# Row stage with guest: the order of the SyncE queue, stores and the next x first, the 35 loads of a tile last

## Chip, cores and metric

The kernel runs on one core of one Trainium2 chip. The metric is device microseconds of one execution; lower is better. A profiled execution gives the trace that is read here. Engines are named as in the profile: PE is TensorE, DVE is VectorE, ACT is ScalarE, POOL is GpSimd, SP is SyncE, whose queue issues every DMA of this stage.

## What is computed

Two image blocks in a row on x (8 images, 96 channels, 48 x 48). Only the first one is touched here:

```
x_proj = x_flat @ W_in; x_2d = silu(depthwise_conv3x3(x_ssm) + conv_b)
for each row of 48 pixels:  B, C, d = x_row @ W_sB, x_row @ W_sC, softplus(x_row @ W_sd + b_sd)
    h = exp(d_t * A) * h + d_t * B_t * x_t;   y_t = h . C_t      (forward and reversed)
the same along columns; then merge, gate, project
```

The second block has the same kind of scan along the whole image, a normalisation and a residual sum.

## The kernel before

The kernel is a chain of stages: row scan with the projection of the first block as a guest in it (`bidir_block` with `project`, class `Projection`), column scan (`bidir_block` without it), merge, projection of the second block, its scan, norm. The change is in the SP program of `bidir_block`, and its moved lines run only, or in another order only, where there is a guest, which is the row stage. The column stage has LEAD = 0 and no guest.

A tile is 8 rows of one image: 6 tiles an image, 48 in all. The state has 16 entries for each of 8 rows, so 128 partitions, and the 192 channels go in two halves of 96. PE, ACT and DVE walk in steps of one half. I call the two steps of a tile the even and the odd step. In every step 12 fills run: 6 decay fills (line 864) and 6 drive fills (line 870) go from PE into two PSUM banks and are emptied by ACT (lines 944 and 947), so PE and ACT alternate. DVE then scans forward (line 986) and backward (line 992). PE reduces the scanned states with C (line 884), backward ones between fills 1 to 5, forward ones between fills 6 to 8, one step and two steps later. ACT copies the sums into `y_sb` (line 927) at fills 1 and 8 of the step two later, and SP stores them (lines 812 and 813).

The guest is the projection of the tile that lies three tiles ahead. In the even step ACT cuts x into three shifted copies (line 584) at fills 0, 1 and 2, and PE convolves them in groups of three taps, six matmuls of its trace each (line 529), from fill 3 on. ACT also computes softplus, and DVE and ACT split values into three bf16 parts of a record (lines 631, 636, 641, 660, 667, 669, 673). The record goes to DRAM (line 513), xact and C go there too (lines 503 to 508), and the record comes back three tiles later as the operands of the fills.

Each engine runs its program in order, and so does SP. In one SP step of number g, before the change, it does:

- for tile g - 3: wait for `c_built`, load `c_raw` (line 783), wait for the record's store, wait for the fills of tile g - 5, and issue 34 loads: 6 of `dt_rows`, 12 of `u_rows`, 16 of `b_diag` (lines 792, 796, 799);
- load x of tile g, after `x_cut` says that tile g - 1 has been cut (line 499);
- store xact and C of tile g - 1, after `x_cm_done` and `c_copied` (lines 503 to 508);
- store the record of tile g - 2, after `rec_done` (line 513);
- store y of tile g - 6 with 6 DMAs, after `y_copied` (line 812).

`y_sb` has two buffers, so ACT, before it overwrites one in an even step, waits until the stores of the tile two before have landed (lines 951 to 953, the copy at 927):

```
if o_place % 2 == 0 and since(o_trip, 1):
    act.wait_ge(y_stored[o_place // 2], 16 * SETS * DIRS * o_trip)
copy_y(o_q, o_place, d)
```

This wait stands at fill 1 of the even step, between the first and the second of the three cuts of x. PE waits for the loads of a tile at the start of its even step (line 895). PE, ACT and DVE run a hardware loop whose trip is four steps, two tiles, after two unrolled trips; SP's trip is six tiles.

Of the kernel before, what the change touches and what calls it, by code (L numbers as in the profile page):

```python
# [32 lines left out]
DI = 2 * CM  # L33
# [43 lines left out]
def pipeline(eng, body, per_trip, trips, depth):  # L77

    total = per_trip * trips
    for trip in range(PEELED):  # L80
        for place in range(per_trip):
            body(Stage(trip, place, per_trip, total))
    with eng.Fori(PEELED, trips) as trip:
        for place in range(per_trip):
            body(Stage(trip, place, per_trip, total))
    for n in range(depth):
        body(Stage(trips + n // per_trip, n % per_trip, per_trip, total))


def since(step, first):  # L90

    return not isinstance(step, int) or step >= first
# [583 lines left out]
def bidir_block(nc, ctx, tag, kind, a_log, consts, scratch, first_dir, operands, project=None):  # L676


    def sb(name, shape, dtype=F32):
        return ctx.enter_context(nc.sbuf_tensor(f"{tag}_{name}", shape, dtype))  # L680
# [6 lines left out]
    DIRS = 2  # L687
# [4 lines left out]
    SETS = STEPS // 16  # L692
# [14 lines left out]
    y_sb = [[sb(f"y_sb{i}_{d}", [128, SETS, DI]) for d in range(DIRS)] for i in range(2)]  # L707
# [17 lines left out]
    y_copied = [sem(f"y_copied{d}") for d in range(2)]  # L725
    y_stored = [sem(f"y_stored{i}") for i in range(2)]
    if project:
        guest = Projection(nc, ctx, tag + "_p", *project, consts, scratch, ahead[:].rearrange("p c t -> p (c t)"))
    else:
        guest = None  # L730
    LEAD = 3 if guest else 0
    HOST = 2 * LEAD

    def dt_base(par, half):
        return 32 * par + 64 * half
# [6 lines left out]
    def y_view(b, k, a):  # L742
        if kind == "row":
            return y_out.rearrange("(b k s a t) e -> b k a t s e", b=IMAGES, k=CHUNKS, s=SEQ, a=SETS)[b, k, a]
        return y_out.rearrange("(b a t k s) e -> b k a t s e", b=IMAGES, a=SETS, k=CHUNKS, s=SEQ)[b, k, a]

    def dt_view(b, k, part):
        return tokens(scratch["rec"], b, k)[:, :, part * REC:part * REC + DI]

    def u_view(b, k, part):  # L750
        return tokens(scratch["rec"], b, k)[:, :, part * REC + DI:part * REC + 2 * DI]

    def b_view(b, k, s, ts):
        return tokens(scratch["rec"], b, k)[:, :, PARTS * REC:][s, ts].rearrange("t (q n) -> q t n", q=NCOMBO)

    def c_view(b, k):
        return scratch["c_" + kind].rearrange("b k s n t -> b k (s n) t")[b, k]
# [10 lines left out]
    @block.sync  # L768
    def _(sp):
        sp.dma_start(spread_f[:], consts["spread"]).then_inc(c_loaded, 16)  # L770
        sp.dma_start(mask[:], consts["mask"]).then_inc(c_loaded, 16)
        for s in range(SEQ):
            sp.dma_start(a_exp[s * NS:(s + 1) * NS, :], a_log).then_inc(c_loaded, 16)
        if guest:
            guest.sync_start(sp)

        def step(s):
            if at := s.at(LEAD):
                i, k, b = at
                par, done = k % 2, loaded[k % 2]  # L780
                if since(i, 2):
                    sp.wait_ge(c_built, i - 1)
                sp.dma_start(c_raw[par][:], c_view(b, k)).then_inc(c_loads[par], 16)
                if guest:
                    sp.wait_ge(guest.rec_stored, 16 * (i + 1))
                if since(i, 2):
                    sp.wait_ge(filled, FILLS * (2 * i - 2))
                for half in range(2):
                    ts = slice(half * HALF, (half + 1) * HALF)
                    for part in range(PARTS):  # L790
                        at_ = dt_base(par, half) + part * SEQ
                        sp.dma_start(dt_rows[at_:at_ + SEQ], dt_view(b, k, part)[:, ts]).then_inc(done, 16)
                    for q, n_q, _ in B_COPIES:
                        for part in range(n_q):
                            at_ = U_BASE * half + (q + part) * SEQ
                            sp.dma_start(u_rows[par][at_:at_ + SEQ], u_view(b, k, part)[:, ts]).then_inc(done, 16)
                    for s_ in range(SEQ):
                        at_ = U_BASE * half + s_
                        sp.dma_start(b_diag[par][at_:at_ + NCOMBO * SEQ - SEQ + 1:SEQ, :, s_ * NS:(s_ + 1) * NS], b_view(b, k, s_, ts)).then_inc(done, 16)
            if guest:  # L800
                if at := s.at(0):
                    guest.sync_load(sp, *at)
                if at := s.at(1):
                    guest.sync_store_x(sp, *at)
                if at := s.at(2):
                    guest.sync_store_rec(sp, *at)
            if at := s.at(LEAD + 3):
                i, k, b = at
                for d in range(DIRS):
                    sp.wait_ge(y_copied[d], 2 * i + 2)  # L810
                    for a in range(SETS):
                        sp.dma_start(y_view(b, k, a)[:, :, (first_dir + d) * DI:(first_dir + d + 1) * DI],
                                     y_sb[k % 2][d][:, a, :]).then_inc(y_stored[k % 2], 16)

        pipeline(sp, step, CHUNKS, IMAGES, LEAD + 3)
        if guest:
            guest.sync_end(sp)
        for y in y_stored:
            sp.wait_ge(y, 16 * SETS * DIRS * (TILES // 2))
# [1161 lines left out]
```

## Time and profile before

| | |
|---|---|
| median of 3 runs | 7993.77 us (7992.25 to 7997.16) |
| the profiled execution itself | 8000.34 us, its span 7998.5 us |
| busy share of the span: PE, DVE, ACT | 73%, 77%, 58% |
| row stage | from the start to about 2703 us |

The views read are: the busy time of the engines in chosen stretches; the waits by line; the timeline of each engine, in which a row is start, length, engine, line, operation, tiles and, in brackets, the idle time ahead of it with what ended it; the DMA issues; one tile's instructions. The row stage is some third of the span, and only that third is looked at.

### The profile page before, as it was taken

To read this page: it belongs to the slowest core of one execution; us is meant where nothing else is said; L and a number is where in the kernel's file an instruction comes from. 1 tells how busy PE (TensorE), PEld (TensorE's weight loads), DVE (VectorE), ACT (ScalarE), POOL (GpSimd) and SP (SyncE) were. 2 spreads that over 40 slices of the span, in tenths; PEclk is the share of its full clock that TensorE was granted. 3 is DMA by queue.
4 is the path that set the end of the run, shared out by engine and by line. 5 is a ranking of instruction groups with operands and counts; after the bars stand their busy time and mean duration, and the time that the engine had idled before them with its cause. 6 is when DMAs were issued, how large, how long until landed. Compare 5 with 4: busy or idle time off the path is not lost. (4 is left out here: it accounts for less than half of the span.)

```text
span 7998.5 us, 178227 instructions
## 1 busy us (share of the span) xinstructions
PE 5845.8 (73%) x69896; PEld 3778.7 (47%) x69896; DVE 6150.1 (77%) x2272; ACT 4640.2 (58%) x6152; POOL 1905.3 (24%) x1025
## 2 busy tenths in 40 slices
PE   7877878878777466666666679989984555555587
PEld 5555555555555344444444445568871222222243
DVE  4887777888778799999999953323338999999754
ACT  5666666666666455555555521137765666666565
POOL 0000000000001288888888810001110000000001
PEclk7888888888888778787888889999996777777788
DMA  3333333333333233333333345523443333333354
GB/s 59 66 70 66 65 68 61 72 68 61 70 67 68 42 52 52 53 53 53 53 53 53 54 130 169 166 84 105 110 106 57 55 56 55 55 55 54 67 120 99
DMA packets 1156800, 584.36 MB, mean 73 GB/s; under 512 B 932336, under 2 KB 1109824, under 8 KB 1146880
## 3 DMA queue, kind: packets, MB, share of 16 engines
q1 hardware_dynamic: 1156096, 574.29, 36.3%
q8 instruction: 525, 8.60, 0.5%
q14 instruction: 179, 1.47, 0.1%
HBM read 363.16 MB, written 211.17 MB: 72 GB/s over the span
## 5 line engine op out<-in xcount | busy, mean ns | idle before, releaser
L835 POOL TENSOR_TENSOR c_diag<-col_c_raw,col_mask 128x96 f32<-128x96 f32 x192 | 1555.1, 8128 | 413.3 <-PE col_p_y L884 333.2
L986 DVE TENSOR_TENSOR_SCAN row_ahead<-row_decay,row_drive 128x4704 f32<-128x4704 f32 x96 | 956.1, 9960 | 144.1 <-ACT row_drive L947 144.1
L986 DVE TENSOR_TENSOR_SCAN col_ahead<-col_decay,col_drive 128x4704 f32<-128x4704 f32 x96 | 965.0, 10052 | 34.2 <-ACT col_drive L947 34.2
L1348 DVE TENSOR_TENSOR_SCAN seq_inputs<-seq_decay,seq_inputs 128x1568 f32<-128x1568 f32 x288 | 983.6, 3416 | 3.2
L992 DVE TENSOR_TENSOR_SCAN col_drive<-col_decay,col_drive 128x4704 f32<-128x4704 f32 x96 | 955.9, 9957 | 3.3
L992 DVE TENSOR_TENSOR_SCAN row_drive<-row_decay,row_drive 128x4704 f32<-128x4704 f32 x96 | 955.4, 9952 | 0.2
L947 ACT ACTIVATE col_drive<-col_p_fill 128x768 f32<-128x768 f32 x576 | 507.9, 924 | 567.7 <-PE col_p_fill L870 565.1
L529 PE MATMUL row_p_bank<-row_p_w_conv,row_p_x_var 96*128 96x192 f32 (+1 forms) x2592 | 651.6, 399 | 241.3 <-ACT row_p_x_var L584 218.8
L947 ACT ACTIVATE row_drive<-row_p_fill 128x768 f32<-128x768 f32 x576 | 526.5, 925 | 442.5 <-PE row_p_fill L870 436.6
L944 ACT ACTIVATE row_decay<-row_p_fill,row_neg_a 128x768 f32<-128x768 f32 x576 | 575.3, 1012 | 343.9 <-PE row_p_fill L864 335.2
L835 POOL TENSOR_TENSOR c_diag<-row_c_raw,row_mask 128x96 f32<-128x96 f32 x192 | 122.5, 669 | 2519.6 <-PE row_p_y L884 2432.5
L1287 ACT ACTIVATE seq_inputs<-seq_p_fill 128x768 f32<-128x768 f32 x576 | 528.2, 917 | 306.4 <-DVE seq_inputs L1348 158.8
L944 ACT ACTIVATE col_decay<-col_p_fill,col_neg_a 128x768 f32<-128x768 f32 x576 | 556.4, 1033 | 255.3 <-DVE col_drive L992 137.2
L884 PE MATMUL col_p_y<-col_ahead,c_diag 128*32 128x96 f32 x9216 | 457.9, 353 | 315.5 <-issue 171.1
L529 PEld LDWEIGHTS row_p_bank<-row_p_w_conv,row_p_x_var 96*128 96x128 f32 (+1 forms) x2592 | 509.8, 228 | 329.2 <-ACT row_p_x_var L584 237.4
L1290 ACT ACTIVATE seq_decay<-seq_decay 128x768 f32<-128x768 f32 x576 | 556.6, 966 | 181.9 <-DVE seq_decay L1329 172.9
L1184 PE MATMUL seq_p_fill<-u_rows,b_diag 48*128 48x96 bf16 x4608 | 242.2, 238 | 559.1 <-DVE seq_decay L1329 559.1
L1329 DVE TENSOR_TENSOR seq_decay<-seq_p_fill,seq_neg_a 128x768 f32<-128x768 f32 x576 | 520.9, 945 | 37.9 <-PE seq_p_fill L1178 25.2
L884 PE MATMUL col_p_y<-col_drive,c_diag 128*32 128x96 f32 x9216 | 459.0, 354 | 114.8 <-DVE col_drive L992 110.6
L884 PEld LDWEIGHTS col_p_y<-col_ahead,c_diag 128*32 128x32 f32 x9216 | 326.2, 136 | 374.1 <-issue 182.2
L1184 PEld LDWEIGHTS seq_p_fill<-u_rows,b_diag 48*128 48x128 bf16 x4608 | 140.2, 108 | 724.5 <-DVE seq_decay L1329 693.3
L884 PE MATMUL row_p_y<-row_ahead,c_diag 128*32 128x96 f32 x9216 | 456.0, 353 | 23.2 <-DVE row_ahead L986 12.1
(162 smaller groups left out, 9545.4 us busy)
## 6 DMA issues: line engine op xcount, KB each, us to landing
u_rows<-rec_dram SPq DMA_DIRECT2D x1152, 72.0 KB
merge_y_in<-y_dram SPq DMA_DIRECT2D x48, 1152.0 KB, 5.6
rec_dram<-row_p_rec SPq DMA_DIRECT2D x48, 972.0 KB, 5.4
dt_rows<-rec_dram SPq DMA_DIRECT2D x576, 72.0 KB
u_rows<-u_seq_dram SPq DMA_DIRECT2D x576, 72.0 KB
y_dram<-row_y_sb SPq DMA_DIRECT2D x288, 96.0 KB, 2.7
y_dram<-col_y_sb SPq DMA_DIRECT2D x288, 96.0 KB, 2.2
b_diag<-rec_dram SPq DMA_DIRECT2D x1536, 4.5 KB
```

What stands on the lines that cost most here:

```text
L529: mm = pe.matmul(self.bank[:, sub // 2, sub % 2 * 256:sub % 2 * 256 + DI], self.x_var[0:rows, dx, at:at + 128], self.w_conv[0:rows, tap, : ...
L835: c = pool.tensor_tensor(c_diag[k][:, j::4, j * SEQ:(j + 1) * SEQ], c_raw[k][:, j::4].unsqueeze(2).broadcast_to([128, STEPS // 4, SEQ]), m ...
L884: mm = pe.matmul(p_y[d][32 * col:32 * col + 32, one * HD:(one + 1) * HD], c_diag[par][:, t, :], state[:, :, 1 + t], start=(j == 0), stop=( ...
L944: act.activation(place_of(decay[h], group), pieces(p_fill[n % RING]), ACT.Exp, scale=neg_a[:, 0:1]).then_inc(decay_out, 1)
L947: act.activation(place_of(drive[h], group), pieces(p_fill[n % RING]), ACT.Copy).then_inc(drive_out, 1)
L986: dve.tensor_tensor_scan(flat(ahead[:]), flat(decay[h][:]), flat(drive[h][:]), 0.0, ALU.mult, ALU.add).then_inc(scanned[0], 1)
L992: dve.tensor_tensor_scan(flat(drive[h][:])[:, back], flat(decay[h][:])[:, back], flat(drive[h][:])[:, back], 0.0, ALU.mult, ALU.add).then_ ...
L1184: mm = pe.matmul(bank[:, half, t * HD:(t + 1) * HD], b_diag[par][k_rows, t0 + t, :], u_rows[par][k_rows, t0 + t, ch], start=True, stop=True)
L1287: act.activation(place_of(to, n), pieces(p_fill[n % RING]), ACT.Copy).then_inc(drive_out, 1)
L1290: act.activation(place_of(decay[h], n), place_of(decay[h], n), ACT.Exp).then_inc(decay_done, 1)
L1329: dve.tensor_tensor(dst, src, by, ALU.mult).then_inc(decay_out, 1)
L1348: v = dve.tensor_tensor_scan(tile, flat(decay[h][:, third * HD // 3:(third + 1) * HD // 3, :]), tile, 0.0, ALU.mult, ALU.add)
```

## The change

The SP step issues in another order. Nothing else changes: the same DMAs, the same waits, with the same counts.

```diff
         def step(s):
+            if guest:
+                if at := s.at(3):
+                    guest.sync_store_rec(sp, *at)
+                if at := s.at(2):
+                    guest.sync_store_x(sp, *at)
+                if at := s.at(0):
+                    guest.sync_load(sp, *at)
+            if at := s.at(LEAD + 3):
+                i, k, b = at
+                for d in range(DIRS):
+                    sp.wait_ge(y_copied[d], 2 * i + 2)
+                    for a in range(SETS):
+                        sp.dma_start(y_view(b, k, a)[:, :, (first_dir + d) * DI:(first_dir + d + 1) * DI],
+                                     y_sb[k % 2][d][:, a, :]).then_inc(y_stored[k % 2], 16)
             if at := s.at(LEAD):
...
-            if guest:
-                if at := s.at(0):
-                    guest.sync_load(sp, *at)
-                if at := s.at(1):
-                    guest.sync_store_x(sp, *at)
-                if at := s.at(2):
-                    guest.sync_store_rec(sp, *at)
-            if at := s.at(LEAD + 3):
-                i, k, b = at
-                for d in range(DIRS):
-                    sp.wait_ge(y_copied[d], 2 * i + 2)
-                    for a in range(SETS):
-                        sp.dma_start(y_view(b, k, a)[:, :, (first_dir + d) * DI:(first_dir + d + 1) * DI],
-                                     y_sb[k % 2][d][:, a, :]).then_inc(y_stored[k % 2], 16)
```

Step g now stores the record of tile g - 3, xact and C of tile g - 2, loads x of tile g, stores y of tile g - 6, and then issues the 35 loads (`c_raw` and the 34) of tile g - 3.

## Rows read from the trace of the kernel before

**Rows 1.** Stretches: two early tiles, the long steady part, 3 us after a cut.

```profile
core 0: us, PE busy (x) PEld busy (x) DVE busy (x) ACT busy (x) POOL busy (x), PEclk, DMA share, GB/s
151.01:252.62 101.61, 86.20 (x1165) 59.56 (x1162) 89.66 (x17) 69.63 (x95) 2.68 (x8) 0.87 0.36 65
259.68:2507.93 2248.25, 1799.57 (x23781) 1252.18 (x23781) 1803.27 (x328) 1435.91 (x1928) 55.09 (x164) 0.84 0.36 67
...
1251.00:1254.00 3.00, 3.00 (x18) 2.23 (x20) 3.00 (x1) 1.24 (x2) 0.00 (x0) 0.50 0.68 66
```

**Rows 2.** Waits, 259.68 to 2507.93: total us, times, longest.

```profile
PE row_p_bank L529 <- ACT row_p_x_var L584: 207.0, 42, 6.8
...
ACT row_y_sb L927 <- DMA y_dram<-row_y_sb: 136.6, 41, 5.3
```

**Rows 3.** Timeline of ACT, start of one even step.

```profile
1244.76 0.41 ACT L927 ACTIVATE row_y_sb<-row_p_y 128x288 f32<-128x288 f32 x1 [2.69 <-DMA y_dram<-row_y_sb]
...
1247.71 0.58 ACT L584 ACTIVATE row_p_x_var<-row_p_xp 96x480 f32<-96x480 f32 x1
```

**Rows 4.** Timeline of SP around the same step.

```profile
1237.22 5.82 SPq L812 DMA_DIRECT2D y_dram<-row_y_sb  x6
...
1244.25 1.26 SPq L792 DMA_DIRECT2D dt_rows<-rec_dram  x3
...
1261.47 7.84 SPq L799 DMA_DIRECT2D b_diag<-rec_dram  x8
1269.59 0.35 SPq L499 DMA_DIRECT2D row_p_xp<-in_x  x1
```

**Rows 5.** Timeline of PE in the same step.

```profile
1248.35 2.29 PE L529 MATMUL row_p_bank<-row_p_w_conv,row_p_x_var 96*128 96x192 f32 x6 [4.21 <-ACT row_p_x_var L584]
```

**Rows 6.** Timeline of PE, convolution groups, early and at the end.

```profile
155.75 1.24 PE L529 MATMUL row_p_bank<-row_p_w_conv,row_p_x_var 96*128 96x192 f32 x6 [1.37 <-ACT row_p_x_var L584]
...
205.02 2.29 PE L529 MATMUL row_p_bank<-row_p_w_conv,row_p_x_var 96*128 96x192 f32 x6 [1.56 <-ACT row_p_x_var L584]
...
211.86 1.24 PE L529 MATMUL row_p_bank<-row_p_w_conv,row_p_x_var 96*128 96x192 f32 x6
...
259.68 2.29 PE L529 MATMUL row_p_bank<-row_p_w_conv,row_p_x_var 96*128 96x192 f32 x6 [3.87 <-ACT row_p_x_var L584]
...
2507.93 2.29 PE L529 MATMUL row_p_bank<-row_p_w_conv,row_p_x_var 96*128 96x192 f32 x6 [5.25 <-ACT row_p_x_var L584]
```

**Rows 7.** Timeline of ACT, two early even steps.

```profile
198.61 0.99 ACT L944 ACTIVATE row_decay<-row_p_fill,row_neg_a 128x768 f32<-128x768 f32 x1
...
204.39 0.58 ACT L584 ACTIVATE row_p_x_var<-row_p_xp 96x480 f32<-96x480 f32 x1
...
256.09 0.41 ACT L927 ACTIVATE row_y_sb<-row_p_y 128x288 f32<-128x288 f32 x1 [2.18 <-DMA y_dram<-row_y_sb]
```

**Rows 8.** Timeline of DVE, end of an early even step.

```profile
220.79 1.41 DVE L660 TENSOR_TENSOR row_p_rest<-row_p_vals,row_p_rec 128x1200 f32<-128x1200 f32 x1 [0.72 <-ACT row_p_rec L631]
222.68 9.96 DVE L986 TENSOR_TENSOR_SCAN row_ahead<-row_decay,row_drive 128x4704 f32<-128x4704 f32 x1 [0.48 <-ACT row_drive L947]
```

**Rows 9.** Timeline of PE, run-in: first fill after the first loads.

```profile
71.83 12.37 PE L529 MATMUL row_p_bank<-row_p_w_conv,row_p_x_var 96*128 96x192 f32 x54 [3.10 <-ACT row_p_x_var L584]
...
96.64 0.82 PE L864 MATMUL row_p_fill<-dt_rows,row_spread 24*128 24x384 bf16 x4 [1.94 <-DMA b_diag<-rec_dram]
```

**Rows 10.** Timeline of SP, run-in: first and last of the first tile's loads.

```profile
71.45 1.07 SPq L792 DMA_DIRECT2D dt_rows<-rec_dram  x3
...
87.48 7.61 SPq L799 DMA_DIRECT2D b_diag<-rec_dram  x8
```

**Rows 11.** Timeline of DVE, run-out, first step without a convolution.

```profile
2562.55 0.76 DVE L667 SCALAR_TENSOR_TENSOR row_p_vals<-row_p_vals,row_p_mag 128x576 f32<-128x576 f32 x1 [0.70 <-ACT row_p_mag L626]
```

**Rows 12.** DMA issues, 259.68 to 2507.93: KB each, median us to landing.

```profile
y_dram<-row_y_sb SPq DMA_DIRECT2D x246, 96.0 KB, 2.8
```

**Rows 13.** Instructions on `b_diag`: duration ns min/median/max.

```profile
L799 SPq DMA_DIRECT2D b_diag<-rec_dram x657: 707/728/2387, 259.3 to 2507.4; - x165
```

## The prediction

> **What bounds the kernel now.** I read the stretches first. The change touches the row stage alone, and its steady part, from the convolution at 259.68 to that at 2507.93, is 42 even steps and 41 tile periods, (2507.93 - 259.68) / 41 = 54.84 us each [rows 6]. In it no engine is full: PE and DVE are both busy for 80% of 2248 us [rows 1]. So the stage is a loop of waits, and the view of the waits is next. ACT waited 41 times, 136.6 us in all, for a y store to land, and PE waited 42 times, 207.0 us, for the cut x [rows 2]. The timelines show that the second follows from the first. In one even step ACT stood 2.69 us until the y stores had landed, copied y at 1244.76, and ended the last cut at 1247.71 + 0.58 = 1248.29 [rows 3]; PE, idle for 4.21 us, began the convolution at 1248.35 [rows 5]. PE had been done with everything else since 1244.14. The reader is to see that ACT's wait is inside PE's.
>
> Why is the store late? SP issues it in order. In this step it issued the six y stores at 1237.22 to 1243.04, just ahead of ACT's need, and then c_raw and the 34 loads, 1244.25 to 1269.31 [rows 4]. By the program the y stores stand behind the record's store, which needs the last ACT work of the odd step; so they can never go out before the even step begins. Their landing takes only 2.8 us [rows 12].
>
> **What the change does.** From one set of loads to the next the queue held: x(g-1), xact and C(g-2), record(g-3), y(g-7). It now holds: record(g-3), xact and C(g-2), x(g), y(g-6). So x and y run a whole tile earlier relative to the loads, and record and xact keep their place. The price is that the loads stand behind x(g), which waits for the cut of tile g-1, and behind six more y issues.
>
> **Terms of the sum.**
>
> *The y wait.* y(g-6) goes out just after the cut in the even step of tile g-1 and is needed one tile later, some 35 us after it lands. The wait goes altogether. What that is worth the trace shows directly, since the first tiles have no earlier y to wait for: between 155.75 and 205.02 one period took 49.27 us, with the copies, fills, reductions and loads all there, and the next took 259.68 - 205.02 = 54.66, of which 2.18 was the first y wait [rows 6, 7], so 52.48 without it. The second holds the loop's turn that comes every two tiles, so the pair is a fair sample: 101.75 us, 50.88 a tile. Gain 54.84 - 50.88 = 3.96 a tile, times 42 even steps = 166 us. The waits alone are 136.6 + 2.18 = 138.8 [rows 2, 7]. The other 27 us is the clock: granted 0.87 in the early pair and 0.84 in the steady part [rows 1]. After PE's long idle the granted clock is 0.50, 1.2 of 2.4 GHz [rows 1], and a convolution group takes 2.29 us [rows 5], elsewhere 1.24 [rows 6]. In the early pair, with PE idle for 1.37 and 1.56, the first and the last of the six groups took 1.24, the four between them 2.29 [rows 6].
>
> The Trainium skill, TensorE: Matmul & The Clock Gate, section "What's actually happening", says that the slow clock is the default state and that activity releases it. By that rule the shorter wait gives back clock as well; the two granted clocks above agree in direction, and the extreme of it is the clock rival below.
>
> *The loads, later.* From the start of an even step (198.61) the last cut ends after 204.97 - 198.61 = 6.36 us [rows 7]. Then x 0.5, the y stores and c_raw 7.03 (1237.22 to 1244.25), the 34 loads 25.1 [rows 4], and 96.64 - 95.09 = 1.55 from the last issue to the PE that waited for it [rows 9, 10]: 40.5 us. They are needed at the next even step, 49.27 at the earliest. About 8 us stay. (Before, the loads' last issue ended 21 us after the cut, 1269.31 against 1248.29; now it is 33.) Cost zero, the cover being those 8 us; if it goes, each us more of issues costs a us a tile. c_raw is later by the same and its user, POOL, was busy for 55 of 2248 us [rows 1]: zero. x(g) and xact have more than half a tile in hand: zero. The six y issues take the same 5.8 us of SP as before.
>
> *Run-in.* The first tile's loads are on the path: PE waited for them, 96.64 [rows 9]. They began at 71.45 [rows 10]; they now stand behind x(3), which waits for the cut that PE saw at 71.83, so they begin at about 71.83 + 0.5 + 0.5 = 72.9. Cost 1.5 us, at most the whole 2 us that PE waited there once more; at least zero.
>
> *Run-out.* Two more y waits lie after 2507.93. DVE, which sets the pace there, lost 0.7 us by them [rows 11]. Gain 0.7.
>
> *Next late.* After the change PE still waits some 1.5 us for the cut, as in the early pair. DVE had idle times of 0.72 and 0.48 left in the even step there [rows 8], so a further 1.2 us could be won before DVE stands beside PE and ACT.
>
> Sum: -166 + 1.5 - 0.7 = -165. The profiled execution took 8000.34; its span is 7998.5, and it stands 6.6 us above the median. 8000.34 - 165 = 7835 for it, 7993.77 - 165 = **7828 us** for the median.
>
> **Rivals.**
>
> *One for one (7856).* Only the waited time comes back and the clock falls as deep as now: 138.8 + 0.7 - 1.5 = 138; 7994 - 138 = 7856. For it: four of six groups were slow in the early pair too. Against it: 50.88.
>
> *The clock stays up (7723).* No group after the cut runs at 1.2 GHz. Against the early pair this saves two groups a tile, 2 x 1.05, and some 0.4 in the fills between them (estimated by the same halving): 2.5 x 42 = 105 more; 7828 - 105 = 7723. Against it: with PE idle of 1.4 to 1.6 us the clock fell all the same, and DVE has only 1.2 us left [rows 8].
>
> *No change (7994).* The store's wait is hidden anyway, or another takes its place on ACT in full. For it: DVE and PE are both at 80%. Against: the 49.27. A rule speaks for this rival: The Trainium skill, DMA: Bandwidth & Descriptors, section "Issuing engines are not separate DMA queues", says that the sequencer's time to initiate a DMA is usually small relative to the DMA itself; by it, where a DMA stands in a queue would hardly matter, and the time would be 7994. Here the rows say the reverse: 25.1 us of issues against 2.8 to land. A wait replaced in part falls between 7870 and 7978.
>
> *Slower: the loads come too late (8538).* Place: PE's wait for the loads at the start of the even step. Then the period is the chain from the cut: 40.5 + 0.8 for the first fill = 41.3 plus whatever the issues take longer. It decides from a period of 54.84 on, so from 13.5 us more. The nearest price: a b_diag issue took 728 ns in the median and 2387 at the longest [rows 13]; all 16 at the longest add 26.5: period 67.8, 13 us a tile, times 42 = 544, so 8538. For it: y's bytes now go out right ahead of the loads. Against: the DMA engines are busy 0.36 of the time [rows 1] and long issues are rare.
>
> **Chances and range.** Forecast (7800 to 7850) 0.58; one for one (to 7870) 0.17; clock stays up 0.10; replaced in part 0.05; no change 0.06; slower 0.04. Changes below 0.2%, 16 us, can't be told from none. Faster 0.58 + 0.17 + 0.10 + 0.05 = 0.90, same 0.06, slower 0.04. The range takes in the forecast, the one-for-one case and half of the clock rival: 7780 to 7868, 0.58 + 0.17 + 0.05 = 0.80.
>
> **What would show it.** In the waits, ACT for y is gone and PE for the cut is 1.3 to 1.7 us a time; SP issues y a few us after the cut, and loads end about 39 us into the even step; PE waits for no load except in the run-in; the row period is 50 to 51.5 us; the column stage and all behind it keep their lengths. Wrong would be: a PE wait for b_diag or dt_rows in the steady part, a new ACT wait for any store, or a period above 54.

## The result, and the profile after

| | before | after |
|---|---|---|
| median of 3 runs | 7993.77 us (7992.25 to 7997.16) | 7754.73 us (7750.11 to 7759.33) |
| profiled execution | 8000.34 us, span 7998.5 | 7750.11 us, span 7748.3 |
| granted clock of it | 0.825 | 0.844 |

The ratio is 0.97, 95% interval 0.9678 to 0.9722: the kernel is faster by 239 us. Forecast were 165 (7828 us), with a range that ended at 7780; the time lies 25 us below it, between the forecast and the rival "the clock stays up" (7723).

Where the time came from. These are the stretches of the kernel after, one early period and the steady part, cut at the same convolutions as in [rows 1] (the columns are those of [rows 1]):

```profile
156.81:254.13 97.32, 81.66 (x1160) 56.38 (x1160) 90.21 (x17) 69.78 (x95) 4.51 (x8) 0.91 0.38 69
254.13:2268.86 2014.73, 1703.85 (x23780) 1180.09 (x23781) 1794.88 (x329) 1430.50 (x1928) 69.08 (x164) 0.90 0.40 74
```

The first line is two periods, 48.66 us a tile. The second is the 41 periods of the steady part: 2014.73 / 41 = 49.14 us a tile, against 54.84 [rows 6], and 233.5 us shorter in all. PE executed 23780 matmuls of the trace in it, before 23781 [rows 1], and was busy with them for 1703.85 us, before 1799.57: 95.7 us less for the same work, at a granted clock of 0.90 against 0.84. The rest of the 233.5 us, 137.8, is idle time.

The main waits of the same stretch (total us, times, longest):

```profile
DVE row_ahead L986 <- ACT row_drive L947: 119.7, 65, 2.9
...
PE row_p_bank L529 <- ACT row_p_x_var L584: 59.4, 41, 1.6
...
PE row_p_fill L864 <- issue: 53.2, 20, 3.3
...
DVE row_p_rest L660 <- ACT row_p_rec L631: 42.1, 21, 4.3
```

ACT's wait for the landing of y, 136.6 us in 41 times [rows 2], has gone from the list; no line for `b_diag`, `dt_rows` or another store took its place. PE's wait for the cut fell from 207.0 [rows 2] to 59.4, by 147.6 us.

SP's timeline around one even step shows the new order:

```profile
1130.55 0.45 SPq L513 DMA_DIRECT2D rec_dram<-row_p_rec  x1
...
1141.00 0.36 SPq L499 DMA_DIRECT2D row_p_xp<-in_x  x1
1141.66 4.58 SPq L790 DMA_DIRECT2D y_dram<-row_y_sb  x6
...
1147.15 1.22 SPq L806 DMA_DIRECT2D dt_rows<-rec_dram  x3
...
1164.50 7.97 SPq L813 DMA_DIRECT2D b_diag<-rec_dram  x8
1180.13 0.45 SPq L513 DMA_DIRECT2D rec_dram<-row_p_rec  x1
```

The record still goes first; x goes as soon as the cut is done, y just behind it, and the issuing of the loads ends at 1172.47. PE began the next even step at 1180.73, 8.3 us later. The last issue still has to land, 1.55 us in the prediction's working, so by that estimate some 6.7 us were left.

PE's timeline of the same kernel: the first fill of the run-in, the two early convolutions, and those of two steady steps:

```profile
98.24 0.82 PE L864 MATMUL row_p_fill<-dt_rows,row_spread 24*128 24x384 bf16 x4 [3.57 <-DMA b_diag<-rec_dram]
...
156.81 1.24 PE L529 MATMUL row_p_bank<-row_p_w_conv,row_p_x_var 96*128 96x192 f32 x6 [1.52 <-ACT row_p_x_var L584]
...
204.02 1.24 PE L529 MATMUL row_p_bank<-row_p_w_conv,row_p_x_var 96*128 96x192 f32 x6 [1.36 <-ACT row_p_x_var L584]
...
1140.90 1.24 PE L529 MATMUL row_p_bank<-row_p_w_conv,row_p_x_var 96*128 96x192 f32 x6 [1.58 <-ACT row_p_x_var L584]
...
1728.20 2.29 PE L529 MATMUL row_p_bank<-row_p_w_conv,row_p_x_var 96*128 96x192 f32 x6 [1.38 <-ACT row_p_x_var L584]
```

The reader is to compare the second and third line with the first two of [rows 6]. They are the same two tiles, with nearly the same idle time ahead (1.52 and 1.36 against 1.37 and 1.56), and neither had a wait for y ahead of its convolution. Before, four of their six groups were slow; after, none. Over all 42 even steps, of the first three groups after each cut (those whose six matmuls the timeline shows together, a group above 1.7 us being called slow), 89 of 118 were slow before and 21 of 124 after. The excess over 1.24 us adds up to 94.5 us before and 21.6 after, 73 of the 95.7 us. By lines, PE was busy in the steady part for 75.2 us less with the convolution (line 529: 555.4 before, 480.2 after), 8.5 less with the decay fills and 2.0 less with the drive fills. Another 10.5 us are in line 570 (129.5 before, 119.1 after), which stands in the odd step, far behind the groups; why it ran faster too stays open.

Outside the steady part: the run-in and the two early periods gave 259.68 - 254.13 = 5.6 us, the run-out, to the first DMA of the column stage, 3.8, all behind it 7.3, of which 0.9 in the column stage. With the 233.5 that is the 250.2 by which the two spans differ; the median moved by 239, since the profiled execution of before lies 6.6 us above its median and that of after 4.6 below.

**A correction to the description ahead of the prediction.** It says that the moved lines run in another order only where there is a guest. The y block has no such condition: it stands ahead of the loads in the column stage too. The column stage's first DMA and the first load of the merge, in the views of these two tiles, before:

```profile
L770 SPq DMA_DIRECT2D col_spread_f<-in_const_spread x1: 369/369/369, 2708.0 to 2708.0; - x1
...
L1452 SPq DMA_DIRECT2D merge_y_in<-y_dram x48: 383/384/1408, 4680.1 to 5239.3; - x48
```

and after:

```profile
L770 SPq DMA_DIRECT2D col_spread_f<-in_const_spread x1: 363/363/363, 2465.1 to 2465.1; - x1
...
L1452 SPq DMA_DIRECT2D merge_y_in<-y_dram x48: 383/384/443, 4436.3 to 4994.2; - x48
```

4680.1 - 2708.0 = 1972.1 us against 4436.3 - 2465.1 = 1971.2: 0.9 us less. In the kernels below that stretch took 1973.0 and 1971.6 us with the column stage's y stores in the old place (the first two) and 1973.0 and 1972.2 with them in the new one (the two with a spare copy). So the overlooked part made no difference that can be told.

### The profile page after: what moved, and what is told of

It reads as the page before. It is cut to its first block and busy times, and to the rows that moved or that the text cites. A ratio compares the mean times of both kernels' runs of the same rounds, so it can differ in the third digit from the quotient of the medians.

```text
span 7748.3 us, 178221 instructions
## 1 busy us (share of the span) xinstructions
PE 5734.6 (74%) x69896; PEld 3695.2 (48%) x69896; DVE 6143.8 (79%) x2272; ACT 4636.2 (60%) x6152; POOL 1925.0 (25%) x1025
## 5 line engine op out<-in xcount | busy, mean ns | idle before, releaser
L835 POOL TENSOR_TENSOR c_diag<-row_c_raw,row_mask 128x96 f32<-128x96 f32 x192 | 140.2, 761 | 2259.0 <-PE row_p_y L884 2168.3
L529 PE MATMUL row_p_bank<-row_p_w_conv,row_p_x_var 96*128 96x192 f32 (+1 forms) x2592 | 569.2, 360 | 95.3 <-ACT row_p_x_var L584 72.5
L529 PEld LDWEIGHTS row_p_bank<-row_p_w_conv,row_p_x_var 96*128 96x128 f32 (+1 forms) x2592 | 442.1, 201 | 177.7 <-ACT row_p_x_var L584 91.0
L1184 PEld LDWEIGHTS seq_p_fill<-u_rows,b_diag 48*128 48x128 bf16 x4608 | 140.5, 109 | 724.6 <-DVE seq_decay L1329 693.6
```

Source lines behind the costliest of these rows:

```text
L529: mm = pe.matmul(self.bank[:, sub // 2, sub % 2 * 256:sub % 2 * 256 + DI], self.x_var[0:rows, dx, at:at + 128], self.w_conv[0:rows, tap, : ...
L835: c = pool.tensor_tensor(c_diag[k][:, j::4, j * SEQ:(j + 1) * SEQ], c_raw[k][:, j::4].unsqueeze(2).broadcast_to([128, STEPS // 4, SEQ]), m ...
L1184: mm = pe.matmul(bank[:, half, t * HD:(t + 1) * HD], b_diag[par][k_rows, t0 + t, :], u_rows[par][k_rows, t0 + t, ch], start=True, stop=True)
```

## The experiments

Two theories stood after the result. **Wait and clock:** the whole change is PE's shorter wait at the cut, some 139 us of it one for one and some 100 us of clock that PE keeps. The rival: some of the 239 us comes from another part of the new order (x earlier, the loads last, fewer bytes in each other's way).

**y alone, in the old queue.** In the kernel before, the y block alone moves up, to just behind the x load.

```diff
                 if at := s.at(0):
                     guest.sync_load(sp, *at)
+            if at := s.at(LEAD + 3):
+                ...
+            if guest:
                 if at := s.at(1):
                     guest.sync_store_x(sp, *at)
                 if at := s.at(2):
                     guest.sync_store_rec(sp, *at)
-            if at := s.at(LEAD + 3):
-                ...
```

> The kernel before, with only the six y stores moved, from behind the record's store to just behind the load of x (so behind the 34 loads and ahead of xact, C and the record). My theory: the whole gain comes from ACT's wait for the y stores, which needs y to stand ahead of the stores that wait for the odd step; x and the loads may stay where they were. It expects ACT's wait for y gone, PE's wait for the cut 1.3 to 1.7 us, a row period near 49.1 us and 7740 to 7770 us. Rival, the place of x and of the loads does it: no gain, 7994 us. Half and half would be near 7870.

Measured 7763.42 us (7758.93 to 7772.04), ratio 0.9711 (0.9694 to 0.9727). Its SP timeline:

```profile
1155.67 7.22 SPq L799 DMA_DIRECT2D b_diag<-rec_dram  x8
1163.16 0.35 SPq L499 DMA_DIRECT2D row_p_xp<-in_x  x1
1163.80 4.35 SPq L808 DMA_DIRECT2D y_dram<-row_y_sb  x6
...
1174.34 0.36 SPq L503 DMA_DIRECT2D xact_dram<-row_p_x_cm  x1
```

The loads still go first, ahead of x, and y goes out 20.7 us after the convolution began (at 1143.06 on PE's timeline), where it was 0.8 us after the change; yet the gain is there, 231 of 239 us. What matters is that y no longer stands behind xact, which goes out at 1174.34, and the record behind that.

**y behind the loads.** The kernel after, with its y block moved behind the `b_diag` loads.

> The changed kernel with the y stores behind the loads instead of ahead of them. My theory: the y stores then go out some 39 us into the even step, land by 46 and are needed at 52, so ACT does not wait; 7745 to 7775 us. Rival, the stores must stand ahead of the loads: the y wait is back and the time near 7994 us.

Measured 7761.5 us (7755.55 to 7771.0), ratio 0.9714 (0.9697 to 0.973). So y need not stand ahead of the loads.

**y at its old moment.** The kernel after, with y one tile later, right behind the stores of the record, xact and C, as it was before; x ahead and the loads last as after.

```diff
                 if at := s.at(2):
                     guest.sync_store_x(sp, *at)
+                if at := s.at(LEAD + 4):
+                    ...
                 if at := s.at(0):
                     guest.sync_load(sp, *at)
```

> The changed kernel with y alone put back to its old moment: the y stores of the tile one earlier, right behind the stores of record, xact and C; x and the loads stay in the new order. My theory: ACT waits for y again, 3.3 to 5 us a tile, PE idles 5 to 7 us at the cut, its clock falls there, and the time is 7985 to 8040 us. Rival, x first and loads last carry the gain: 7755 us.

Measured 8079.22 us (8072.31 to 8088.65), ratio 1.0111 (1.0095 to 1.0128): slower than I expected. Its waits in the steady part, 252.33 to 2582.37:

```profile
PE row_p_bank L529 <- ACT row_p_x_var L584: 273.7, 41, 9.0
...
ACT row_y_sb L934 <- DMA y_dram<-row_y_sb: 209.2, 41, 7.4
```

ACT's wait is back, and longer than before: 209.2 / 41 = 5.10 us a time against 136.6 / 41 = 3.33 [rows 2], since y now stands behind three more issues (xact and the two of C) at the start of the even step. 1.77 x 42 = 74 us is most of the 85 by which it is slower than the kernel before. The size of this I missed; the direction is clear: x first and the loads last brought no gain without y's new place.

**The idle time put back.** If wait and clock are all, then PE idle of the old length must bring the old time back, with the new queue. A spare copy on ACT stands where the wait for y stood, in the kernel after; once of some 0.9 us, once of some 3.25 us (`pad` is of 7 or 29 times 128 elements a partition).

```diff
+                    if guest and n == 1 and o_place % 2 == 0:
+                        act.activation(pad[:], spread_f[:].unsqueeze(1).broadcast_to([128, 7, 128]), ACT.Copy)
                     copy_y(o_q, o_place, d)
```

> The changed kernel with one spare ACT copy of 0.93 us put where the y wait stood, in each even step. PE's idle time at the cut grows from 1.5 to about 2.4 us. Theory, the clock depends on this idle time: at 2.3 us in the odd steps of before it fell in 41 of 44 places, so here too, and the time is 7755 + 43 + 60 to 95 = 7858 to 7893 us. Rival, one for one with no clock: 7798 us.

> The changed kernel with one spare ACT copy of 3.25 us, about the mean y wait of before, at the same place. Theory, wait and clock together are the whole change: the time of before comes back, 7975 to 8005 us, whatever the order of the queue. Rival, the order of the queue has a worth of its own, or no clock: 7755 + 143 = 7898 us.

The long copy gave 7997.09 us (7991.83 to 7999.69), ratio 1.0006 (0.9996 to 1.0016): the time of before, with the queue of after. Its steady part and its wait at the cut:

```profile
267.43:2507.44 2240.01, 1795.37 (x23781) 1251.14 (x23781) 1802.82 (x328) 1560.04 (x1969) 55.07 (x164) 0.84 0.36 67
```

```profile
PE row_p_bank L529 <- ACT row_p_x_var L584: 196.3, 42, 4.8
```

PE's busy time of 1795 us and the clock of 0.84 are those of before as well [rows 1]. The short copy gave 7849.65 us (7843.28 to 7859.48), 95 us more than the kernel after, and below the range that I had expected. Its steady part, in which PE's wait at the cut was 95.7 us, 36.3 more than in the kernel after:

```profile
257.71:2360.40 2102.69, 1758.14 (x23780) 1219.67 (x23781) 1798.64 (x329) 1463.96 (x1969) 55.16 (x164) 0.86 0.38 71
```

That is 88.0 us longer than after the change: PE was busy 54.3 us longer for the same matmuls and idle 33.7 us longer. One step of it on PE's timeline:

```profile
1123.77 2.29 PE L529 MATMUL row_p_bank<-row_p_w_conv,row_p_x_var 96*128 96x192 f32 x6 [2.21 <-ACT row_p_x_var L584]
1125.99 0.50 PE L865 MATMUL row_p_fill<-dt_rows,row_spread 24*128 24x384 bf16 x2
1126.42 2.29 PE L529 MATMUL row_p_bank<-row_p_w_conv,row_p_x_var 96*128 96x192 f32 x6
```

The reader is to see two costs in one place: the idle time in the brackets, and behind it groups of 2.29 instead of 1.24 us, with the fill between them at 0.50 where it takes 0.34 in the kernel after. Of its groups 64 of 122 were slow, and the granted clock was 0.86 against 0.90: the 54.3 us are the clock's part.

**The clock alone.** The opposite test: keep the wait for y, and keep PE at work during it. In the kernel before, PE does spare matmuls into the bank that the convolution overwrites, ahead of its wait for the cut (16 of 128 columns in one even step of two, 32 in the other).

```diff
             if n == 3:
-                pe.wait_ge(self.x_cut, g + 1)
                 if since(g, 1):
                     pe.wait_ge(self.sel_copied, g)
+                for _ in range(16 if place == 0 else 32):
+                    pe.matmul(self.bank[:, 0, 0:128], self.ident[:], self.ident[:], start=True, stop=True)
+                pe.wait_ge(self.x_cut, g + 1)
```

> The kernel before, queue unchanged, y wait still there; PE runs 16 or 32 spare matmuls (128 columns, f32, results thrown away) while it waits for the cut, in the first and the second tile of a loop trip, 2.3 and 4.6 us at full clock. My theory says some 95 us of the gain is PE running slow after its idle time. Then the convolution groups after the cut take 1.24 instead of 2.29 us although the wait is as long as before, and the time is 7895 to 7925 us. Rival, the slow groups have another cause than this idle time: 7994 us, or more where the spare matmuls are late.

Measured 7961.35 us (7948.55 to 7964.19), ratio 0.9959 (0.9945 to 0.9974): a miss. No group was slow (0 of 124), but the spare work cost more than I had put on it. Its PE timeline:

```profile
1117.83 1.03 PE L886 MATMUL row_p_y<-row_drive,c_diag 128*32 128x96 f32 x17 [3.15 <-issue]
...
1171.08 7.41 PE L544 MATMUL row_p_bank<-row_p_ident 128*128 128x128 f32 x64
1178.33 1.14 PE L529 MATMUL row_p_bank<-row_p_w_conv,row_p_x_var 96*128 96x192 f32 x6
```

32 spare matmuls (64 records) took 7.41 us, 0.23 each, where I had reckoned with 0.14; so PE came to the cut late. And PE now stood 3.15 us at line 886 with nothing to wait for that the profile shows, "issue"; over the steady part that line has 58.1 us in 20 times, once a trip of the loop. The test did not separate what it should.

The same in the kernel after, 8 spare matmuls, failed in the same way:

> The changed kernel with 8 spare matmuls (1.1 us) on PE while it waits the 1.5 us for the cut. In the profile of the changed kernel slow groups after the cut still cost some 22 us in all, with the fills between some 26. Theory: they go, 7728 to 7738 us. Rival, what still slows the clock there stems from earlier idle times, or PE is made late: 7755 us or above.

7766.12 us (7765.03 to 7771.3), 0 of 120 groups slow, PE late by the 2 us of spare work against 1.45 of wait, and the same gap at line 886, 43.6 us in 20 times.

So I made the spare work of few wide matmuls instead, 384 columns, 3 and 6 of them:

```diff
+                for _ in range(3 if place == 0 else 6):
+                    pe.matmul(self.bank[:, 0, 0:2 * DI].rearrange("p (t c) -> p t c", c=DI),
+                              self.ident[0:CM, :], self.w_conv[0:CM, 0:2, :], start=True, stop=True)
```

> As e4, but the spare work is 3 or 6 matmuls of 384 columns (0.73 us each at full clock by the matmuls of that width in line 562: 2.2 and 4.4 us, against PE's mean idle times of 3.7 and 6.1), so that PE is not late at the cut and the loop does not grow by as many instructions. Theory, the clock falls because of this idle time and is worth some 95 us by itself: the y wait stays as in the kernel before, the groups after the cut take 1.24 us, 7895 to 7925 us. Rival, the clock matters only together with the wait, or PE's slow groups were hidden behind ACT: 7970 to 7994 us.

Measured 7895.81 us (7881.56 to 7912.71) against 7996.89 of the kernel before on the same chip, ratio 0.9869 (0.9852 to 0.9885). Its waits, 248.88 to 2414.10:

```profile
ACT row_y_sb L929 <- DMA y_dram<-row_y_sb: 140.5, 41, 5.3
```

its steady part:

```profile
248.88:2414.10 2165.22, 1849.19 (x24152) 1252.03 (x24152) 1803.45 (x328) 1434.18 (x1928) 55.34 (x164) 0.90 0.36 69
```

and on PE the six spare matmuls of one even step, and the three of the next with the first group behind them:

```profile
1145.34 4.14 PE L544 MATMUL row_p_bank<-row_p_w_conv,row_p_ident 96*128 96x384 f32 x12
...
1199.95 3.27 PE L544 MATMUL row_p_bank<-row_p_w_conv,row_p_ident 96*128 96x384 f32 x6
1203.62 1.24 PE L529 MATMUL row_p_bank<-row_p_w_conv,row_p_x_var 96*128 96x192 f32 x6 [0.41 <-ACT row_p_x_var L586]
```

The wait for y is whole, 140.5 us against 136.6 [rows 2], and the time is 101 us less. PE still waits a little behind the spare work (55.9 us), and 28 of 123 groups are slow, much as after the change. Without the spare matmuls, 137.7 us, PE was busy for 1711.5 us, 88 less than before, and the steady part is 83.0 us shorter in this execution, the longest of the four. So the clock by itself is worth some 83 to 101 us here. With 138.8, the waits as the prediction took them, that is 222 to 240, against the 239 that the change gained: the two parts are nearly all of it or all.

**What is left.** After the change PE still waits 59.4 us and 21 groups are slow. Two kernels go on from it. The kernel after was not run again beside them; the kernel before was, at 7996.89 us, 3 us from its time in the first table, so the differences to the kernel after are good to a few us. One gives PE a single spare matmul of 384 columns in that wait:

> The changed kernel with one spare matmul of 384 columns (0.73 us) in the 1.45 us wait for the cut. Theory: the remaining slow groups (21.6 us in the profile of the changed kernel) mostly go and PE is not late: 7730 to 7745 us. Rival, in e7 it was not PE's lateness or the longer loop that cost, but something of the spare work itself: 7755 to 7775 us.

7730.31 us (7726.12 to 7732.62), ratio 0.9666 (0.965 to 0.9682), 24 us below the kernel after, 0 of 124 groups slow. The other makes ACT cut x earlier, two shifted copies at fill 0 and one at fill 1, instead of one at each of fills 0, 1 and 2:

```diff
-            if n == 2:
+            for dx in ((0, 1), (2,), ())[n]:
...
+            if n == 1:
                 a.then_inc(self.x_cut, 1)
```

> The changed kernel with the three cuts of x done at fills 0, 0 and 1 instead of 0, 1 and 2, so that the cut ends before PE asks for it. Theory, what is left of PE's wait (1.45 us x 42 = 61 us) and of the slow groups (22 us) is still priced as before, one for one: 7755 - 45 to 80 = 7675 to 7710 us. Rival, VectorE, idle for little in the even step, or ACT's emptying of the fills takes its place: 7740 to 7760 us.

7692.62 us (7677.47 to 7697.39), ratio 0.9623 (0.9607 to 0.9639): the best of all, 62 us below the kernel after. The two steady parts, first the spare matmul:

```profile
252.49:2240.40 1987.91, 1712.37 (x23862) 1168.59 (x23863) 1794.22 (x329) 1430.64 (x1928) 71.07 (x164) 0.92 0.40 75
```

then the early cut:

```profile
240.53:2201.69 1961.16, 1687.71 (x23784) 1171.36 (x23781) 1794.73 (x329) 1423.17 (x1929) 225.86 (x164) 0.90 0.41 76
```

With the early cut PE no longer waits for it at all, and 13 of 123 groups are slow. But part of the idle time comes back at the next place, where PE waits for ACT ahead of the decay fills:

```profile
PE row_p_fill L865 <- ACT row_decay L945: 50.6, 41, 1.3
```

In the kernel after, this wait was 30.1 us. So the time fell by 62 us and not by the 59.4 + 21.6 that the wait and the slow groups there come to. DVE's 1795 us of 1961 are 92%; what could still be won in this stage is bounded by that.

## Why the prediction missed

**The step that failed** is the second half of the term "The y wait": "The other 27 us is the clock". It was mis-sized. The waits came out nearly as put, 138.8 us: PE's idle time in the steady part fell by 137.8. The clock measured 95.7 us by PE's busy time, and 83 to 101 by the wide spare matmuls in the kernel before: three to four times the 27. The gain was 54.84 - 49.14 = 5.70 us a tile where the prediction had 3.96.

The 27 came from two early tiles, 50.88 us a tile, taken as "a fair sample" since they held both turns of the loop. They held no fair share of slow groups: four of six, where the 42 steps of the kernel after, with the same idle time, held 21 of 124. In the kernel after, the same two tiles took 48.66 us each. So two tiles stood for 42, on a quantity that the trace itself showed to vary: [rows 6] have one group of 1.24 and one of 2.29 us after idle times of 1.37 and 1.56.

The rival "the clock stays up" was put aside for the wrong reason, "with PE idle of 1.4 to 1.6 us the clock fell all the same". It fell in two tiles. The rule of the Trainium skill, TensorE: Matmul & The Clock Gate, "What's actually happening", that activity releases the throttle, had the right sign and more weight than I gave it: granted clock 0.84 with 4.93 us of idle time at the cut in the mean, 0.90 with 1.45. Why just those two tiles of the kernel before ran slow stays open; nothing was tried on it.

The other steps of the prediction:
- **Cause and place.** y behind the record was the cause, y's place alone the remedy (7763.42), and the wait ended altogether.
- **The rule on issuing.** By the Trainium skill, DMA: Bandwidth & Descriptors, "Issuing engines are not separate DMA queues", the sequencer's time to initiate a DMA is usually small relative to the DMA itself; the prediction drew from it the rival of no change, 7994. Here 231 to 239 us hung on the order in one queue. What did it was not the issues ahead of y, as y behind the 34 loads cost nothing (7761.5), but that y stood behind the record, which waits for the last work of the odd step.
- **The loads.** Their issuing was expected to end 33 us after the cut, with 8 us to spare behind the landing; 1172.47 - 1140.90 = 31.6, and some 6.7. No wait for them in the steady part.
- **Run-in and run-out.** 1.5 us of cost expected; the first fill began at 98.24 instead of 96.64, 1.6 later. The run-out gave 3.8 us where 0.7 was expected.
- **Next late.** PE's wait for the cut, 1.3 to 1.7 expected, 59.4 / 41 = 1.45 measured. Ahead of line 660 DVE now has a gap in only 21 of the steps, 42.1 us in all, before in 41, 168.0 us; it did not yet set the time, as the two last kernels show.
- **Period.** 50 to 51.5 expected, 49.14 measured: the same miss as the clock's.

No rival of the slower side showed: no load was late, and the one slower kernel, with y at its old moment, was slower by the old wait grown longer.

## What to carry to other kernels

A wait of PE cost its length here and what PE did at a lower clock behind it; read the second from the busy time of the same instructions over all repetitions, not from two of them. A store that frees a buffer should not queue behind stores that wait for later work; whether it stands ahead of or behind the loads made no difference here. When a wait is gone, price the one that shows next by the same two parts, and look for the wait behind it: the short one left here came to 81 us by its parts and brought 62.

## What the runs showed that I had not expected

- After short idle times slow groups come in some steps and not in others. Over the even steps, mean idle time at the cut and slow groups: 0.64 us, 0 of 124 (one spare matmul); 1.45, 21 of 124 (after); 2.34, 64 of 122 (short copy); 4.67, 101 of 119 (long copy); 4.93, 89 of 118 (before).
- A float32 matmul of 128 columns took 0.23 us back to back (7.41 us for 32), one of 384 columns 4.14 / 6 = 0.69 us, both at a granted clock of 1.00. Where the granted clock over three of 384 columns was 0.67, they took 3.27 us, 1.09 each: there part of the spare work itself ran slow. The trace shows each matmul as two records.
- 8 to 32 more instructions a step in PE's loop brought a new gap of "issue" at line 886, 43.6 to 58.1 us in 20 trips. With 3 and 6 wide ones it was 7.9 us in 16 times, with a single one it does not show. Why stays open; the number of instructions was not varied by itself.
